# Edge attention of a two-layer graph network: groups of one tile in place of pairs, and another order on ScalarE and VectorE

## The chip, the cores and the metric

The kernel runs on one core of one Trainium2 chip. The metric is the device time of one execution in microseconds (us); the time of a kernel is the median of its runs. The change is compared with the kernel before in its own runs.

## What is computed

The reference is two layers of a graph network over 3,125 nodes of 256 features and 50,000 edges sorted by destination. Each layer has a graph part, a dense mixing part and a part with routed experts. The change touches the graph part of the second layer alone, an attention over the edges that enter a node. Cut to what matters (N is the number of nodes; z and h_s are projections of the nodes):

```python
e = leaky_relu(concat([z[edge_src], z[edge_dst], w]) @ W_att.T, negative_slope=0.01)
m = segment_max(e, edge_dst, num_segments=N)
e_exp = exp(e - m[edge_dst])
denom = segment_sum(e_exp, edge_dst, num_segments=N)
alpha = e_exp / denom[edge_dst]
agg = segment_sum(alpha[:, None] * z[edge_src], edge_dst, num_segments=N)
h_new = relu(where(deg > 0, h_s + agg, h))
return h + h_new
```

## The kernel before, in words

**Tiles, groups and blocks.** The nodes are cut into 25 blocks of R = 125 destinations. The edges are laid out in slots, and 128 slots are a tile. A group is GT1 tiles whose edges all end in the same 125 destinations, so that one accumulation (one matmul result added to one row block of `AGG`) serves a group. With GT1 = 2 the last group of each destination block is padded to 256 slots: `slots` (L40) gives G1 = 220 groups, T1 = 440 tiles. The work goes in blocks of TB = 8 tiles, NB1 = 55 of them, each of GB = 4 groups, halved into two "pairs" of 4 tiles, since one PSUM bank holds the scores of 4 tiles.

**The stage.** Five functions, one for each engine, run the stage between two barriers. They meet only through semaphores.

- POOL, `p_edges1` (L1721): one indirect DMA a tile fetches 128 rows of 258 numbers of `tab1` (features, the source's score, a one for the denominator) into a ring of 32 tiles. From the 33rd tile on it waits until the tile's place has been summed (`e1_sum`).
- VectorE, `v_e1` (L1787), in iteration b: `v1_scores(b)` (L1744, the scores of the 8 tiles), `v1_acc(b-2)` (L1783, one accumulation a group, each behind a drain and the wait for its sum; the numbers of the destination blocks are loaded into registers ahead of it, L879, once every two iterations), `v1_max(b)` (L1751 twice, then seven small operations, the running maximum of each destination and the biases and rescaling factors that follow from it), `v1_prob(b-1)` (L1774 twice, the larger of two exponentials, which is the exponential of the leaky score), `v1_far(b+1)` (L1736, which slot belongs to which destination).
- ScalarE, `a_e1` (L1843): `a1_scores(b)` (L1815, 8 masks `xe`, one a tile), `a1_exp(b-1)` (L1821, the rescaling factors; L1829 and L1830, two exponentials a group, since the bias is a group's), `a1_turned(b-1)` (L1840, two copies from PSUM).
- TensorE, `t_e1` (L1886): `t1_sum(b-2, 1)`, `t1_scores(b)` (L1859, 8 transposes), `t1_turn(b-1)` (L1869, 8 transposes), `t1_sum(b-1, 0)` (L1881, two matmul instructions a tile; a group's tiles add up in one of two PSUM banks, 6 and 7, used in turn, so that the sum of group g waits for the accumulation of group g-2, `e1_acc`).

After its last gather POOL adds a bias to all of `X` (L2247), and the stage ends at a barrier. The stage behind it begins with L2070 on VectorE.

The order of each engine's work is the order in which it is written here; no scheduler moves it. The sum and the bank it goes to:

```python
m = t.matmul(psum[6 + g % 2][0:R, 0:ROW1], Ps[:, j % 2, w * GT1 + k, :], ...
```

and an accumulation:

```python
v.scalar_tensor_tensor(a, a, rsc[:, b % 2, w:w + 1], psum[6 + g % 2][0:R, 0:ROW1], ALU.mult, ALU.add)
```

Of the kernel before, what the change touches and what calls it, by code (L numbers as in the profile page):

```python
# [5 lines left out]
ALU = mybir.AluOpType  # L6
# [5 lines left out]
AX_X = mybir.AxisListType.X  # L12
# [6 lines left out]
R = N // NT  # L19
# [11 lines left out]
TOKS = ((0, 2), (2, 3))  # L31


GT0, GT1 = 1, 2
TB0, RING0 = 8, 16
TB = 8
RING1 = 4
# [50 lines left out]
def gps_kernel(nc, A, out):  # L88
    ctx = ExitStack()
    with ctx:  # L90
# [36 lines left out]
        gblk1 = sb("gblk1", [128, G1], I32)  # L127
# [10 lines left out]
        psum = [ctx.enter_context(nc.psum_tensor(f"bank{b}", [128, 512], F32)) for b in range(8)]  # L138
# [21 lines left out]
        c = Carver(SCR)  # L160
# [19 lines left out]
        c = Carver(WD)  # L180
# [7 lines left out]
        c = Carver(WD)  # L188
# [59 lines left out]
        c = Carver(SCR)  # L248
# [70 lines left out]
        c = Carver(SCR)  # L319
# [89 lines left out]
        c = Carver(SCR)  # L409
# [239 lines left out]
        c = Carver(SCR)  # L649
# [177 lines left out]
        c = Carver(SCR)  # L827
# [66 lines left out]
        c = Carver(SCR)  # L894
# [159 lines left out]
        c = Carver(SCR)  # L1054
# [208 lines left out]
        c = Carver(SCR)  # L1263
# [177 lines left out]
        c = Carver(SCR)  # L1441
# [252 lines left out]


        NB1, GB = T1 // TB, TB // GT1
        ROWS0 = [sum(t % RING0 // 4 == q for t in range(T0)) for q in range(RING1)]
        GS = GT1 * 128
        c = Carver(SCR)
# [11 lines left out]
        rsc = c(2, GB, rows=R)  # L1711
        c = Carver(WD)
        c.at = 2 * ROW1 + 4 * D
        E1 = c(2, 2 * GS, rows=R)
        E2 = c(2, 2 * GS, rows=R)
        Ps = c(2, 2 * GT1, R)

        def scores(b, pair):
            return psum[2 * (b % 2) + pair][0:R, :]
# [12 lines left out]
        def v1_far(v, b):  # L1732

            if b >= 2:
                v.wait_ge(S("e1_x"), TB * (b - 1))
            v.tensor_tensor(far[:, b % 2, :].rearrange("p (k r) -> p k r", k=TB),  # L1736
                            iota[:, 1:R + 1].unsqueeze(1).broadcast_to([128, TB, R]),
                            slots_[:, b * TB:(b + 1) * TB, 0].unsqueeze(2).broadcast_to([128, TB, R]), ALU.not_equal)
# [8 lines left out]
        def v1_max(v, b):  # L1747

            for pair in range(2):
                v.wait_ge(S("e1_dt"), 2 * b + pair + 1)  # L1750
                v.tensor_reduce(gmx[:, b % 2, 2 * pair:2 * pair + 2],  # L1751
                                scores(b, pair).rearrange("p (w e) -> p w e", w=2), AX_X, ALU.max)
            v.drain()
            g, q = slice(b * GB, (b + 1) * GB), b % 2
            after = slice(b * GB + 1, (b + 1) * GB + 1)
            v.tensor_tensor(gmx[:, q, :], gmx[:, q, :], dG[:, g], ALU.add)
            v.drain()
            v.scalar_tensor_tensor(lk[:, q, :], gmx[:, q, :], 0.01, gmx[:, q, :], ALU.mult, ALU.max)
            v.drain()
            v.tensor_tensor_scan(mrun[:, after], blk_new[:, g], lk[:, q, :], mrun[:, b * GB:b * GB + 1],  # L1760
                                 ALU.add, ALU.max)
            v.drain()
            v.tensor_tensor(fall[:, q, :], mrun[:, g], blk_new[:, g], ALU.add)
            v.tensor_tensor(bsA[:, q, :], dG[:, g], mrun[:, after], ALU.subtract)
            v.scalar_tensor_tensor(bsB[:, q, :], dG[:, g], 0.01, mrun[:, after], ALU.mult, ALU.subtract)
            v.drain()
            v.tensor_tensor(fall[:, q, :], fall[:, q, :], mrun[:, after], ALU.subtract).then_inc(S("e1_max"), 1)
# [7 lines left out]

        def v1_acc(v, b, pair, blocks):

            for w in range(2 * pair, 2 * pair + 2):
                g = b * GB + w
                v.drain()  # L1780
                v.wait_ge(S("e1_sum"), g + 1)
                a = turn(AGGW[:, ds(blocks[w], 1), :])
                v.scalar_tensor_tensor(a, a, rsc[:, b % 2, w:w + 1], psum[6 + g % 2][0:R, 0:ROW1], ALU.mult, ALU.add  # L1783
                                       ).then_inc(S("e1_acc"), 1)

        def v_e1(v):

            v.wait_ge(S("a1_dg"), 1)
            v.tensor_copy(dG[:, :], psum[1][0:R, 0:G1])
            v.memset(mrun[:, 0:1], FAR)  # L1790
            v1_far(v, 0)
            for b in range(NB1 + 2):
                if b < NB1:
                    v1_scores(v, b)
                if b >= 2:
                    if b % 2 == 0:
                        n = min(2, NB1 - (b - 2))
                        loaded = load_blocks(gblk1, (b - 2) * GB, n * GB)
                    blocks = loaded[b % 2 * GB:][:GB]
                    v1_acc(v, b - 2, 0, blocks)  # L1800
                    v1_acc(v, b - 2, 1, blocks)
                if b < NB1:
                    v1_max(v, b)
                if 1 <= b <= NB1:
                    v1_prob(v, b - 1)
                if b + 1 < NB1:
                    v1_far(v, b + 1)

        def a1_scores(a, b):
            q = b % 2  # L1810
# [7 lines left out]
        def a1_exp(a, b):  # L1818
            q = b % 2
            a.wait_ge(S("e1_max"), b + 1)  # L1820
            a.activation(rsc[:, q, :], fall[:, q, :], ACT.Exp)  # L1821
            for pair in range(2):
                j = 2 * b + pair
                if j >= 2:
                    a.wait_ge(S("e1_pt"), j - 1)
                for w in range(2):
                    at = slice(w * GS, (w + 1) * GS)
                    u = 2 * pair + w
                    a.activation(E1[:, j % 2, at], scores(b, pair)[:, at], ACT.Exp, bias=bsA[:, q, u:u + 1])  # L1829
                    k = a.activation(E2[:, j % 2, at], scores(b, pair)[:, at], ACT.Exp, bias=bsB[:, q, u:u + 1],  # L1830
                                     scale=0.01)
                k.then_inc(S("e1_exp"), 1)

        def a1_turned(a, b):
            for pair in range(2):
                j = 2 * b + pair
                a.wait_ge(S("e1_pt"), j + 1)
                if j >= 2:
                    a.wait_ge(S("e1_sum"), 2 * (j - 1))
                a.copy(Ps[:, j % 2, :, :], psum[4 + j % 2][:, :].rearrange("p (k r) -> p k r", k=2 * GT1)[:, :, 0:R]  # L1840
                       ).then_inc(S("e1_ps"), 1)

        def a_e1(a):  # L1843

            for b in range(NB1 + 1):
                if b < NB1:
                    a1_scores(a, b)
                if b >= 1:
                    a1_exp(a, b - 1)
                    a1_turned(a, b - 1)  # L1850

        def t1_scores(t, b):
            for pair in range(2):
                if b >= 2:
                    t.wait_ge(S("e1_exp"), 2 * (b - 2) + pair + 1)
                for k in range(2 * GT1):
                    u = pair * 2 * GT1 + k
                    t.wait_ge(S("e1_x"), b * TB + u + 1)
                    j = t.transpose(scores(b, pair)[:, k * 128:(k + 1) * 128], xe[:, b % 2, u, :], ident[:, :])  # L1859
                j.then_inc(S("e1_dt"), 1)  # L1860

        def t1_turn(t, b):
            for pair in range(2):
                j = 2 * b + pair
                t.wait_ge(S("e1_p"), j + 1)
                if j >= 2:
                    t.wait_ge(S("e1_ps"), j - 1)
                for k in range(2 * GT1):
                    m = t.transpose(psum[4 + j % 2][:, k * 128:k * 128 + R], E1[:, j % 2, k * 128:(k + 1) * 128],  # L1869
                                    ident[0:R, 0:R])  # L1870
                m.then_inc(S("e1_pt"), 1)

        def t1_sum(t, b, pair):
            j = 2 * b + pair
            t.wait_ge(S("e1_ps"), j + 1)
            for w in range(2):
                g = 2 * j + w
                if g >= 2:
                    t.wait_ge(S("e1_acc"), g - 1)
                for k in range(GT1):  # L1880
                    m = t.matmul(psum[6 + g % 2][0:R, 0:ROW1], Ps[:, j % 2, w * GT1 + k, :],  # L1881
                                 g1[:, (g * GT1 + k) % (RING1 * TB), :], start=(k == 0), stop=(k == GT1 - 1))
                m.then_inc(S("e1_sum"), 1)
# [582 lines left out]
```

## Time and profile before

| | |
|---|---|
| median of 3 runs | 2984.46 us (2983.94 to 2989.35) |
| the profiled execution, its own time | 2973.07 us |
| its span, first to last instruction | 2971.3 us |
| mean granted TensorE clock | 0.789 |
| busy share of the span | PE 65%, weight load 50%, DVE 46%, ACT 30%, POOL 64% |
| share of the chain that ended last | PE 38%, POOL 22%, DVE 12%, DMA 11%, issue 11% |
| the stage of the change | from about 1838 us to about 2453 us |

The span is from one profiled execution; the runs that give the median were others, and the profiled one's own time lies 11.4 us below their median. A busy share is a mean over many stages with different limits, so what the change is worth is read from its own stage: an engine may be busy 73% of a stage and still set its end, if what is left is a fixed gap between its instructions. In a timeline an entry gives start, length, engine, line and tiles; "x8" merges eight instructions, and the bracket tells how long the engine stood idle before it and who released it. A start to the next start, not the length, is what an instruction costs its engine.

### The profile page before, as it was taken

The page shows a single profiled execution, that of the slowest core. Times are in us where ns is not written, and L with a number is a line of the kernel's source. Part 1 is how long each engine was busy: PE and PEld are TensorE (multiplying, and loading weights), DVE is VectorE, ACT ScalarE, POOL GpSimd, SP SyncE. Part 2 cuts the span into 40 slices and gives each one's busy share as a digit, 9 for nine tenths or more (in the row PEclk, how much of TensorE's full clock was granted, in tenths as well). Part 3 has the DMA queues.
Part 4 walks back from the last instruction along what each step waited for, and adds up shares of the span by engine and source line. Part 5 has one row for each costly group of instructions (what it writes and reads, how often), then busy time and mean ns, then how long its engine had stood idle before and what let it go on. Part 6 is the DMA issues. An engine that isn't in the chain of part 4 may idle for free.

```text
span 2971.3 us, 30388 instructions
## 1 busy us (share of the span) xinstructions
PE 1922.9 (65%) x8147; PEld 1480.2 (50%) x8147; DVE 1369.3 (46%) x2945; ACT 899.1 (30%) x2465; POOL 1915.2 (64%) x1882
## 2 busy tenths in 40 slices
PE   0588980177775555439990786667777656689960
PEld 0356760066653334427770453555555542678860
DVE  7645660157654442620006343566666668611108
ACT  0233320023322221202210342666666640123320
POOL 3777777677777777866766774777777741034430
PEclk6788995578787777559995788788888878589985
DMA  4110000244443332122311001333433450189962
GB/s 155 27 27 2 2 2 1 84 137 141 134 127 100 101 101 31 50 76 92 129 55 47 16 20 45 101 103 103 104 101 104 102 46 18 55 278 326 327 224 108
DMA packets 120067, 282.60 MB, mean 95 GB/s; under 512 B 49686, under 2 KB 61821, under 8 KB 110447
## 3 DMA queue, kind: packets, MB, share of 16 engines
q0 software_dynamic: 75328, 138.94, 18.5%
q1 hardware_dynamic: 43288, 135.52, 13.2%
q10 hardware_dynamic: 1300, 6.40, 0.5%
q8 instruction: 60, 0.98, 0.1%
q14 instruction: 91, 0.75, 0.1%
HBM read 246.60 MB, written 34.13 MB: 94 GB/s over the span
## 4 chain that ended last, share of the span: by engine, by line
PE 38%; POOL 22%; DVE 12%; DMA 11%; issue 11%; DVEq 3%; POOLq 2%; ACT 1%; SPq 0%; ACTq 0%; PEldq 0%
POOL slot L807 19%; PE bank L1881 8%; PE bank L874 6%; DMA SCR<-tab,slots 5%; PE bank L1386 4%; PE bank L1376 4%; PE bank L1869 3%; DMA SCR<-in_L_ffn_w 3%; POOL SCR L842 2%; PE bank L1976 2%; PE bank L1987 2%; POOLq L235 2%; PE bank L1590 2%; PE bank L1595 1%; DMA xnT<-hrow,idxX 1%
## 5 line engine op out<-in xcount | busy, mean ns | idle before, releaser
L807 POOL DMA_INDIRECT slot<-rec,place x782 | 819.8, 1048 | 293.3 <-issue 241.7
L1728 POOL DMA_INDIRECT SCR<-tab,slots x440 | 435.2, 989 | 165.5 <-issue 118.8
L842 POOL DMA_INDIRECT SCR<-tab,slots x416 | 434.8, 1045 | 133.8 <-issue 101.2
L874 PE MATMUL bank<-SCR 128*125 128x256 f32 x832 | 295.0, 516 | 321.5 <-DMA SCR<-tab,slots 291.5
L874 PEld LDWEIGHTS bank<-SCR 128*125 128x125 f32 x832 | 203.8, 258 | 403.0 <-issue 280.9
L890 DVE TENSOR_TENSOR AGG<-AGG,bank 125x256 f32 x416 | 175.3, 421 | 259.0 <-PE bank L874 232.0
L1881 PE MATMUL bank<-SCR,WD 128*125 128x258 f32 x880 | 265.5, 459 | 16.4 <-DVE AGG L1783 15.9
L862 ACT ACTIVATE SCR<-SCR,slots 128x125 f32<-128x125 bf16 x416 | 126.0, 386 | 378.2 <-DVE SCR L850 378.2
L1881 PEld LDWEIGHTS bank<-SCR,WD 128*125 128x125 f32 x880 | 193.4, 233 | 77.6 <-issue 29.6
L1869 PE MATMUL bank<-ident,WD 125*128 125x125 f32 x440 | 101.2, 401 | 167.4 <-DVE WD L1774 167.4
L1783 DVE SCALAR_TENSOR_TENSOR AGG<-AGG,SCR,bank 125x258 f32 x220 | 106.2, 483 | 175.8 <-PE bank L1881 174.3
L1869 PEld LDWEIGHTS bank<-ident,WD 125*128 125x128 f32 x440 | 77.7, 208 | 181.0 <-DVE WD L1774 181.0
L1815 ACT ACTIVATE SCR<-SCR 128x125 f32<-128x125 bf16 x440 | 133.3, 388 | 54.5 <-DVE SCR L1744 54.5
L1943 POOL DMA_INDIRECT xnT<-hrow,idxX x64 | 61.6, 962 | 131.9 <-DVEq L237 110.7
L1954 POOL DMA_INDIRECT yt<-xnT,toX x64 | 63.7, 995 | 125.3 <-DVE xnT L2038 116.5
L2038 DVE TENSOR_TENSOR xnT<-bank,WD 128x256 f32<-128x256 f32 x64 | 27.2, 425 | 243.1 <-PE bank L1987 243.1
L1976 PE MATMUL bank<-xnT,SCR 128*128 128x128 f32 x1024 | 129.4, 280 | 8.7 <-DMA SCR<-in_L_ffn_w 8.3
L1976 PEld LDWEIGHTS bank<-xnT,SCR 128*128 128x128 f32 x1024 | 123.2, 194 | 22.4 <-DMA SCR<-in_L_ffn_w 20.6
L1840 ACT COPY WD<-bank 128x500 f32<-128x500 f32 x110 | 63.3, 575 | 207.2 <-PE bank L1869 207.0
L1987 PE MATMUL bank<-SCR 128*128 128x256 f32 x512 | 120.9, 379 | 0.0
L850 DVE TENSOR_TENSOR SCR<-iota,slots 128x1000 bf16<-128x1000 f32 x52 | 62.1, 1196 | 126.0 <-POOLq L235 124.7
L1436 DVE TENSOR_TENSOR xnT<-bank,xnT 128x256 f32<-128x256 f32 (+1 forms) x32 | 13.6, 424 | 227.8 <-PE bank L1386 227.8
(332 smaller groups left out, 3813.5 us busy)
## 6 DMA issues: line engine op xcount, KB each, us to landing
SCR<-in_L_ffn_w SPq DMA_DIRECT2D x80, 1024.0 KB, 7.7
SCR<-tab,slots POOLq DMA_INDIRECT x856, 2.8
slot<-rec,place POOLq DMA_INDIRECT x782, 2.1
XN<-in_edge_attr SPq DMA_DIRECT2D x48, 256.0 KB, 3.1
hrow<-XN SPq DMA_DIRECT2D x10, 625.0 KB
SCR<-yt ACTq DMA_DIRECT2D x10, 625.0 KB
tab<-SCR SPq DMA_DIRECT2D x25, 126.0 KB
X<-in_x SPq DMA_DIRECT2D x1, 3125.0 KB
```

The source lines that it names most:

```text
L807: p.indirect_dma_start(table, bass.IndirectOffsetOnAxis(ap=place[0:lanes, c:c + 1], axis=0), rec[0:lanes, c, :], None).then_inc(S(f"sent{q ...
L842: p.indirect_dma_start(g0[:, u, :], None, tab0, bass.IndirectOffsetOnAxis(ap=slots_[:, t, 1:2].bitcast(I32), axis=0)).then_inc(S(f"rows_in ...
L862: a.activation(sel[:, t % RING0, :], cmp[:, b % 2, k * R:(k + 1) * R], ACT.Identity, scale=slots_[:, t, 2:3]).then_inc(S("e0_sel"), 1)
L874: t.matmul(psum[2 + n % 4][0:R, 0:D], sel[:, n % RING0, :], g0[:, n % RING0, :], start=True, stop=True).then_inc(S("e0_sum"), 1)
L890: v.tensor_tensor(a, a, psum[2 + n % 4][0:R, 0:D], ALU.add).then_inc(S("e0_acc"), 1)
L1376: j = t.matmul(psum[2 + f % 2][:, 0:m.used], w[:, h, :, f], xgT[:, u, h, 0:m.used], start=(h == 0), stop=(h == 1))
L1728: p.indirect_dma_start(g1[:, t % (RING1 * TB), :], None, tab1, bass.IndirectOffsetOnAxis(ap=slots_[:, t, 1:2].bitcast(I32), axis=0)).then_ ...
L1815: a.activation(xe[:, q, k, :], far[:, q, k * R:(k + 1) * R], ACT.Identity, bias=gs[:, q, k:k + 1], scale=-BIG).then_inc(S("e1_x"), 1)
L1869: m = t.transpose(psum[4 + j % 2][:, k * 128:k * 128 + R], E1[:, j % 2, k * 128:(k + 1) * 128], ident[0:R, 0:R])
L1881: m = t.matmul(psum[6 + g % 2][0:R, 0:ROW1], Ps[:, j % 2, w * GT1 + k, :], g1[:, (g * GT1 + k) % (RING1 * TB), :], start=(k == 0), stop=(k ...
L1976: k = t.matmul(psum[2 + n % 2][:, f * 128:(f + 1) * 128], ewX[:, q, h * F1 + f * 128:h * F1 + (f + 1) * 128], xgTX[:, n % 2, h, :], start= ...
L1987: k = t.matmul(psum[4 + n % 4][:, 0:D], htX[:, n % 2, f, :], ewX[:, q, 2 * F1 + f * D:2 * F1 + (f + 1) * D], start=(f == 0), stop=(f == FC ...
```

## The change

GT1 becomes 1: each tile is its own group, with 416 groups and 416 tiles (52 blocks of 8 tiles and 8 groups). The padding is by 128 slots. Everything that was counted by pairs of groups is counted by GP = GB // 2 groups. The register load is made in every iteration. ScalarE does `a1_exp(b-1)` ahead of `a1_scores(b)`; VectorE does `v1_max(b)` behind `v1_prob(b-1)` and `v1_far(b+1)`.

```diff
-GT0, GT1 = 1, 2
+GT0, GT1 = 1, 1
...
+        GP = GB // 2
...
-                v.tensor_reduce(gmx[:, b % 2, 2 * pair:2 * pair + 2],
-                                scores(b, pair).rearrange("p (w e) -> p w e", w=2), AX_X, ALU.max)
+                v.tensor_reduce(gmx[:, b % 2, GP * pair:GP * (pair + 1)],
+                                scores(b, pair).rearrange("p (w e) -> p w e", w=GP), AX_X, ALU.max)
...
-            for w in range(2 * pair, 2 * pair + 2):
+            for w in range(GP * pair, GP * (pair + 1)):
...
                 if b >= 2:
-                    if b % 2 == 0:
-                        n = min(2, NB1 - (b - 2))
-                        loaded = load_blocks(gblk1, (b - 2) * GB, n * GB)
-                    blocks = loaded[b % 2 * GB:][:GB]
+                    blocks = load_blocks(gblk1, (b - 2) * GB, GB)
                     v1_acc(v, b - 2, 0, blocks)
                     v1_acc(v, b - 2, 1, blocks)
-                if b < NB1:
-                    v1_max(v, b)
                 if 1 <= b <= NB1:
                     v1_prob(v, b - 1)
                 if b + 1 < NB1:
                     v1_far(v, b + 1)
+                if b < NB1:
+                    v1_max(v, b)
...
             for b in range(NB1 + 1):
+                if b >= 1:
+                    a1_exp(a, b - 1)
                 if b < NB1:
                     a1_scores(a, b)
                 if b >= 1:
-                    a1_exp(a, b - 1)
                     a1_turned(a, b - 1)
...
-            for w in range(2):
-                g = 2 * j + w
+            for w in range(GP):
+                g = GP * j + w
```

The other edits put GP for 2, TB // 2 for 2 * GT1 and the new sizes of `E1`, `E2` and `Ps` (which hold the same 512 columns and 4 tiles as before).

VectorE, one iteration of `v_e1` before, from the maxima on (L1751 to L1767 is `v1_max`, L1774 `v1_prob`, L1736 `v1_far`, L1744 `v1_scores`, L879 the register load):

```order
L1751 TENSOR_REDUCE SCR<-bank 125x2 x2
L1756 TENSOR_TENSOR SCR<-SCR 125x4
L1767 TENSOR_TENSOR SCR<-SCR 125x4
L1774 TENSOR_TENSOR WD<-WD 125x512 x2
L1736 TENSOR_TENSOR SCR<-iota,slots 128x1000
L1744 TENSOR_TENSOR SCR<-SCR,slots 128x8
L879 TENSOR_LOAD gblk
L1783 ISA
L1783 SCALAR_TENSOR_TENSOR AGG<-AGG,SCR,bank 125x258
```

The last two rows come four times, and then L1751 again; every second time L879 is absent. The same engine with the change, one line number further down:

```order
L1745 TENSOR_TENSOR SCR<-SCR,slots 128x8
L879 TENSOR_LOAD gblk
L1784 ISA
L1784 SCALAR_TENSOR_TENSOR AGG<-AGG,SCR,bank 125x258
L1775 TENSOR_TENSOR WD<-WD 125x512 x2
L1737 TENSOR_TENSOR SCR<-iota,slots 128x1000
L1752 TENSOR_REDUCE SCR<-bank 125x4 x2
L1757 TENSOR_TENSOR SCR<-SCR 125x8
L1768 TENSOR_TENSOR SCR<-SCR 125x8
```

L1784 comes eight times in a row, with an ISA row (the register arithmetic of its address) ahead of each; the maxima stand last, and their small operations are 8 columns wide. ScalarE, one iteration of `a_e1` before:

```order
L1815 ACTIVATE SCR<-SCR 128x125 x8
L1821 ACTIVATE SCR<-SCR 125x4
L1829 ACTIVATE WD<-bank,SCR 125x256
L1830 ACTIVATE WD<-bank,SCR 125x256
L1840 COPY WD<-bank 128x500 x2
```

L1829 and L1830 come four times in turn. With the change:

```order
L1819 ACTIVATE SCR<-SCR 125x8
L1827 ACTIVATE WD<-bank,SCR 125x128
L1828 ACTIVATE WD<-bank,SCR 125x128
L1813 ACTIVATE SCR<-SCR 128x125 x8
L1838 COPY WD<-bank 128x500 x2
```

The exponentials are half as wide, come eight times in turn, and stand ahead of the masks.

## Rows read from the trace of the kernel before

**Rows 1.** The page: POOL's gathers (count, busy us, mean ns, idle before).
```profile
L1728 POOL DMA_INDIRECT SCR<-tab,slots x440 | 435.2, 989 | 165.5 <-issue 118.8
```
**Rows 2.** Who waited for whom, 1850 to 2460 us (total, times, longest).
```profile
DVE AGG L1783 <- PE bank L1881: 174.3, 215, 3.2
...
POOL SCR L1728 <- issue: 116.4, 382, 0.3
...
DVE SCR L1744 <- DMA SCR<-tab,slots: 23.4, 14, 4.3
```
**Rows 3.** Timeline of VectorE, one iteration at its steady pace.
```profile
2110.07 0.16 DVE L1744 TENSOR_TENSOR SCR<-SCR,slots 128x8 f32<-128x8 f32 x1
2112.21 0.48 DVE L1783 SCALAR_TENSOR_TENSOR AGG<-AGG,SCR,bank 125x258 f32 x1 [1.98 <-PE bank L1881]
...
2114.96 0.48 DVE L1783 SCALAR_TENSOR_TENSOR AGG<-AGG,SCR,bank 125x258 f32 x1 [0.39 <-PE bank L1881]
2115.36 1.28 DVE L1751 TENSOR_REDUCE SCR<-bank 125x2 f32<-125x512 f32 x2
...
2118.01 1.28 DVE L1774 TENSOR_TENSOR WD<-WD 125x512 f32<-125x512 f32 x2
2119.22 1.19 DVE L1736 TENSOR_TENSOR SCR<-iota,slots 128x1000 bf16<-128x1000 f32 x1
2120.33 0.16 DVE L1744 TENSOR_TENSOR SCR<-SCR,slots 128x8 f32<-128x8 f32 x1
```
**Rows 4.** Timeline at 2394 us, where a late gather held the block back.
```profile
2394.33 0.17 DVE L1744 TENSOR_TENSOR SCR<-SCR,slots 128x8 f32<-128x8 f32 x1 [4.27 <-DMA SCR<-tab,slots]
...
2395.15 0.48 DVE L1783 SCALAR_TENSOR_TENSOR AGG<-AGG,SCR,bank 125x258 f32 x1 [0.65 <-issue]
...
2395.78 3.77 PE L1881 MATMUL bank<-SCR,WD 128*125 128x258 f32 x8 [2.96 <-DVE AGG L1783]
2395.85 0.48 DVE L1783 SCALAR_TENSOR_TENSOR AGG<-AGG,SCR,bank 125x258 f32 x1 [0.21 <-issue]
...
2397.98 0.48 DVE L1783 SCALAR_TENSOR_TENSOR AGG<-AGG,SCR,bank 125x258 f32 x1 [1.65 <-PE bank L1881]
...
2399.70 0.48 DVE L1783 SCALAR_TENSOR_TENSOR AGG<-AGG,SCR,bank 125x258 f32 x1 [1.24 <-PE bank L1881]
```
**Rows 5.** Timeline in layer 0, whose groups are of one tile (four banks): an accumulation.
```profile
904.95 0.42 DVE L890 TENSOR_TENSOR AGG<-AGG,bank 125x256 f32 x1 [0.20 <-issue]
```
**Rows 6.** Timeline at the stage's last iterations.
```profile
2446.44 1.29 DVE L1774 TENSOR_TENSOR WD<-WD 125x512 f32<-125x512 f32 x2
...
2448.50 3.89 PE L1881 MATMUL bank<-SCR,WD 128*125 128x258 f32 x16
...
2449.78 0.48 DVE L1783 SCALAR_TENSOR_TENSOR AGG<-AGG,SCR,bank 125x258 f32 x1 [2.05 <-PE bank L1881]
...
2452.53 0.48 DVE L1783 SCALAR_TENSOR_TENSOR AGG<-AGG,SCR,bank 125x258 f32 x1 [0.39 <-PE bank L1881]
```
**Rows 7.** Windows of one iteration: length, busy us (count) by engine, granted clock, DMA share.
```profile
2105.60:2108.40 2.80, 0.00 (x0) 0.00 (x0) 2.42 (x11) 0.55 (x2) 2.19 (x3) 0.97 0.39 114
2108.60:2111.90 3.30, 3.30 (x13) 2.79 (x14) 1.63 (x3) 2.02 (x6) 2.56 (x3) 0.54 0.33 86
```
**Rows 8.** Timeline of ScalarE: the masks of a block and one of its eight exponentials.
```profile
2110.93 2.42 ACT L1815 ACTIVATE SCR<-SCR 128x125 f32<-128x125 bf16 x8
...
2113.71 0.46 ACT L1830 ACTIVATE WD<-bank,SCR 125x256 f32<-125x256 f32 x1
```
**Rows 9.** Timeline of the stage's head and of its end on POOL.
```profile
1849.54 0.17 DVE L1744 TENSOR_TENSOR SCR<-SCR,slots 128x8 f32<-128x8 f32 x1 [10.20 <-DMA SCR<-tab,slots]
...
1870.50 0.17 DVE L1744 TENSOR_TENSOR SCR<-SCR,slots 128x8 f32<-128x8 f32 x1 [1.60 <-DMA SCR<-tab,slots]
...
2406.90 13.67 POOL L2247 TENSOR_TENSOR X<-X,g2b 125x6400 f32<-125x6400 f32 x1
2407.90 12.71 DVE L1744 TENSOR_TENSOR SCR<-SCR,slots 128x8 f32<-128x8 f32 x1 [1.85 <-DMA SCR<-tab,slots]
```

More of the change, by code:

```diff
@@ L1713, in gps_kernel @@
         c.at = 2 * ROW1 + 4 * D
-        E1 = c(2, 2 * GS, rows=R)
-        E2 = c(2, 2 * GS, rows=R)
-        Ps = c(2, 2 * GT1, R)
+        E1 = c(2, GP * GS, rows=R)
+        E2 = c(2, GP * GS, rows=R)
+        Ps = c(2, TB // 2, R)
         def scores(b, pair):
@@ L1825, in a1_exp @@
                     a.wait_ge(S("e1_pt"), j - 1)
-                for w in range(2):
+                for w in range(GP):
                     at = slice(w * GS, (w + 1) * GS)
-                    u = 2 * pair + w
+                    u = GP * pair + w
                     a.activation(E1[:, j % 2, at], scores(b, pair)[:, at], ACT.Exp, bias=bsA[:, q, u:u + 1])
@@ L1838, in a1_turned @@
                 if j >= 2:
-                    a.wait_ge(S("e1_sum"), 2 * (j - 1))
-                a.copy(Ps[:, j % 2, :, :], psum[4 + j % 2][:, :].rearrange("p (k r) -> p k r", k=2 * GT1)[:, :, 0:R]
+                    a.wait_ge(S("e1_sum"), GP * (j - 1))
+                a.copy(Ps[:, j % 2, :, :], psum[4 + j % 2][:, :].rearrange("p (k r) -> p k r", k=TB // 2)[:, :, 0:R]
                        ).then_inc(S("e1_ps"), 1)
@@ L1855, in t1_scores @@
                     t.wait_ge(S("e1_exp"), 2 * (b - 2) + pair + 1)
-                for k in range(2 * GT1):
-                    u = pair * 2 * GT1 + k
+                for k in range(TB // 2):
+                    u = pair * (TB // 2) + k
                     t.wait_ge(S("e1_x"), b * TB + u + 1)
@@ L1867, in t1_turn @@
                     t.wait_ge(S("e1_ps"), j - 1)
-                for k in range(2 * GT1):
+                for k in range(TB // 2):
                     m = t.transpose(psum[4 + j % 2][:, k * 128:k * 128 + R], E1[:, j % 2, k * 128:(k + 1) * 128],
@@ L1875, in t1_sum @@
             t.wait_ge(S("e1_ps"), j + 1)
-            for w in range(2):
-                g = 2 * j + w
+            for w in range(GP):
+                g = GP * j + w
                 if g >= 2:
```

## The prediction, made before the changed kernel ran

> **What bounds the kernel now.** I read the page first, then the stage's waits, then the timeline of one iteration, then the places where one engine ran with nothing to wait for.
>
> The page's rows of POOL say that a gather takes 0.99 us [rows 1], and the waits say that before 382 of them POOL stood idle by 0.30 us (116.4 / 382) with nothing to wait for [rows 2]. So POOL issues a tile every 1.29 us, never stops, and a block of 8 tiles costs it 10.3 us. That alone would make POOL the bound. But VectorE's iteration from one L1744 to the next is 2120.33 - 2110.07 = 10.26 us [rows 3] and mostly without a wait for data: only 14 waits for a gather, 23.4 us in all [rows 2]. What it waits for is TensorE's sums, 174.3 us over 215 waits [rows 2]. So two things of nearly the same length run side by side: POOL's gathers, and a loop that passes L1774 (DVE), L1869 (PE), L1840 (ACT), L1881 (PE), L1783 and L1751 (DVE). Taking gathers away pays only if the loop gets no longer for a block; that is the question here.
>
> **What is taken away.** 24 gathers, 24 x 1.29 = 31 us of POOL, and three of 55 iterations of the loop (3 x 10.26 = 31 us). With them go 3 x 16 matmul instructions and as much of everything that is done by the tile or block.
>
> **What is added on VectorE.** I add up one iteration from start to start, with no wait in it:
> - L1744 to the first accumulation 0.82 us (2394.33 to 2395.15), where the register load stands between them [rows 4]. Before, it is made every second time and lies under the wait of 1.98 us for TensorE [rows 3]; with the change it comes every time and that cover is gone, since the first sums are then long done. The whole 0.82 counts.
> - Accumulations: 8 instead of 4. Where nothing held them they came 0.70 us apart (2395.15, 2395.85): 0.48 of work and 0.21 of drain, wait and address [rows 4]. Layer 0, whose groups are of one tile already, shows the same 0.20 us between them, with 0.42 of work [rows 5]. From the last to the next operation 0.40 us [rows 3]. 7 x 0.70 + 0.40 = 5.3 us.
> - The two L1774 1.21, L1736 1.11, the two L1751 and the seven small operations behind them 2.65 us (2115.36 to 2118.01) [rows 3]. The maxima read the same 512 columns. The small operations are 8 columns wide in place of 4; L1744, also 8 wide, takes 0.16 us, no more than the shortest there is, so I add nothing.
>
> Together 0.82 + 5.3 + 1.21 + 1.11 + 2.65 = **11.1 us**, and 52 of these are already as much as 55 of 10.5. This is VectorE's floor, and it is above POOL's 10.3. The bound moves from the gathers to VectorE.
>
> **What TensorE adds to it.** A group's sum waits for the accumulation two groups earlier, since there are two banks. At the full clock two tiles take 0.87 us (0.39 of VectorE's wait and the 0.48 before it), so one takes 0.43 [rows 3]. From the start of the first group's matmuls to its accumulation 1.28 us pass, so the way from TensorE to VectorE costs 1.28 - 0.87 = 0.41 [rows 6]; the way back from the end of an accumulation, 2395.63, to the matmul at 2395.78 costs 0.15 [rows 4]. Round: 0.15 + 0.43 + 0.41 + 0.48 = 1.47 us for two groups, against 1.40 on VectorE. After the first two, that is 3 rounds x 0.07 = 0.2 us more: **11.3 us**.
>
> At the low clock two tiles take 1.72 us (2397.98 to 2399.70) and the way over is 2397.98 - 2395.78 - 1.72 = 0.48 [rows 4]: 0.15 + 0.86 + 0.48 + 0.48 = 1.97 us for two groups, 0.25 more for each accumulation. In the kernel before TensorE stands idle for 2.8 us and more while VectorE does L1751 to L1774, and then gets 0.54 of the full clock for 3.3 us, over L1869 and into the sums [rows 7]. With the change TensorE has done the first two sums about 2.4 us after L1774 (L1869, L1840, two sums and the ways between) and next works when the first accumulation is done: 1.11 + 2.65 + 0.82 + 0.48 + 0.15 = 5.2 us after it. It stands idle for about 2.8 us, as before, so I expect the clock to fall about once an iteration as before; but what comes next is now the accumulations. If 3.3 us at the low clock fall on them, that is 3.3 / 0.98 = 3.4 accumulations of 0.25 us, 0.8 us. The iteration is no multiple of what it was, so it won't always fall there; I take three quarters, 0.6 us. An iteration is then **11.9 us**, between 11.1 (VectorE alone) and 13.3 (the floor with TensorE 11.3, and all 8 accumulations at the low clock, 2.0).
>
> **What costs nothing.** ScalarE: 16 exponentials of 128 columns for 8 of 256. A wide one is 0.46 us long, and at worst a narrow one costs the 0.30 us (2.42 / 8) of a mask of 125 columns, 16 x 0.30 = 4.8 [rows 8]. They now start as soon as the maxima are done and their result is needed after the accumulations, 0.82 + 5.3 = 6.1 us later, so 1.3 us stay free. The masks follow by 4.8 + 2.4 = 7.2 us; TensorE's transposes L1859 are then late for nobody, as the maxima come 6.1 + 1.2 + 1.1 = 8.4 us after the start. If that cover went, each us of it would come on the path. POOL waits before each gather in place of each second one; before, gathers with and without the wait stood the same 0.30 us apart. The single wide operations (copy and matmul of 416 columns for 220) cost some tenths once.
>
> **The stage.** First two iterations, paced by gathers as before: 1870.50 - 1849.54 = 21.0 us [rows 9]. Then 50 x 11.9 = 595. The last two: 0.65 for the load, 8 accumulations 5.5, from L1774 to the first accumulation 2449.78 - 2446.44 = 3.3 [rows 6], 7 x 0.74 + 0.48 = 5.7: 15.2 us. POOL's addition L2247, during which VectorE's L1744 stood for 12.71 us [rows 9]: POOL is by then a full ring ahead, and VectorE is the bound, so I leave 12.7 in. Sum 643.9. Before, the same stretch is 2453.01 - 1849.54 = 603.5 us [rows 6, 9]. **+40.4 us**, against the profiled execution 2973.1 + 40.4 = 3013.5. The runs shown have a median 11.4 us above the profiled one; I take that as the same for both kernels: 2984.5 + 40.4, **3025 us**.
>
> The reorder by itself I cost at nothing: in a loop bound by VectorE's own work the sum of the operations is the same in any order; what it does is to keep exponentials and masks off that path.
>
> **A rule on the addition.** The row shows an operation with two inputs in SBUF, L1744, held for 12.71 of POOL's 13.67 us [rows 9]. The Trainium skill, SBUF — State Buffer, "SBUF: two separate sides", says that a VectorE operation with two SBUF inputs and a GpSimd operation that reads SBUF exclude each other for the whole instruction. The row agrees. By the same rule an accumulation, with one input in PSUM, would run on. That is the third rival.
>
> **The rivals.**
> - *POOL stays the bound* (faster). If accumulations came closer than about 0.58 us, 8 of them would cost 7 x 0.58 + 0.40 = 4.5 and an iteration 10.3 us or less, and the gathers would set the end: 440 - 416 = 24 fewer, 31 us, 2984.5 - 31 = 2953 us. For it: POOL shows no wait worth the name. Against it: 0.70 and 0.62 us where nothing held them [rows 4, 5]. The Trainium skill, VectorE: DVE Perf Modes, "The DRAIN you can't avoid", says that a semaphore between operations costs nothing extra. By that an accumulation would cost the 0.40 us that it costs ahead of L1751, an iteration would be 0.82 + 8 x 0.40 + 4.97 = 9.0 us of VectorE, and the result would be this 2953; the rows with the drain, wait and address between them show 0.20 more. Chance 0.08.
> - *Only VectorE's floor* (no change). TensorE's way over is hidden and the clock stays up, since sums are spread over more time: 50 x 11.1 = 555, stage 603.9, +0.4, 2985 us. Against it: two banks only. Chance 0.09.
> - *The addition falls beside accumulations* and takes 5.5 us less: 3020 us. Against it: it starts about 1 us after the last sum of a block, when VectorE turns to L1774, which has two SBUF inputs. Chance 0.04.
> - *The clock stays low through the accumulations*: 13.3 us an iteration, stage 714, +110, 3095 us. For it: sums in pieces with pauses after each. Against: 0.86 of 0.98 us would be work at that clock, and in the kernel before such a stretch brings the clock back. Chance 0.08.
> - The forecast has 0.71. That the change doesn't do what it says is no case here: the lists of instructions show 416 gathers and eight accumulations a block.
>
> **The numbers.** A measurement can tell about 0.2%, 6 us. Faster 0.08 is the first rival, same 0.09 the second; the rest, 0.83, is slower. The range leaves out the first rival, most of the fourth and part of the forecast's own edges: from the floor, 2986, to 12.6 us an iteration, 2984.5 + 40.4 + 50 x 0.7 = 3060.
>
> **What would show it.** In the profile after: about 11.9 us from L1745 to L1745; L1784 416 times, 0.70 to 0.98 us apart; no wait of L1745 for gathers after the head; POOL's gathers waiting for TensorE's L1880 from the middle of the stage on, by 1 to 2 us a block; a stage of about 644 us. If POOL's gaps stay at 0.30 us to the end, or accumulations stand closer than 0.58 us, I am wrong.

## Result and the profile after

| | before | after |
|---|---|---|
| median | 2986.9 us (2983.94 to 2992.93, 4 runs) | 3058.2 us (3050.91 to 3061.21, 4 runs) |
| ratio, with its 95% interval | | 1.0236 [1.0222, 1.0251] |
| the profiled execution | 2973.1 us | 3061.2 us |
| the stage, first L1744 or L1745 to the end of the last accumulation | 603.5 us | 675.8 us |
| one iteration at a steady pace | 10.3 us | 12.0 to 13.0, mean 12.5 us |

The change costs 71.3 us; 3025 us was forecast, so the result lies 33 us above the forecast and 1.8 us under the upper end of the range. The stage alone is 675.8 - 603.5 = 72.3 us longer, which is the whole difference of the medians. The stages before it differ by up to 20 us from one execution to the next (this stage began between 1848.7 and 1868.3 us in the traces of this study, with the same code ahead of it; of the 88.1 us between the two profiled executions 14.9 lie there), so below I compare stages first and medians second.

The page after, gathers and accumulations, answers to [rows 1]:

```profile
L1729 POOL DMA_INDIRECT SCR<-tab,slots x416 | 412.9, 993 | 256.4 <-PE bank L1880 128.4
...
L1784 DVE SCALAR_TENSOR_TENSOR AGG<-AGG,SCR,bank 125x258 f32 x416 | 200.8, 483 | 183.5 <-PE bank L1880 135.9
```

POOL, which before stood idle for no more than some 0.30 us ahead of a gather, now stands idle 138 times until TensorE's sums have freed a place in the ring, 0.93 us each (128.4 / 138, the usual 0.30 in it): the gathers no longer set the pace. The waits of 1830 to 2560 us, answering to [rows 2], say who does:

```profile
PE bank L1880 <- DVE AGG L1784: 179.5, 58, 17.5
...
DVE AGG L1784 <- PE bank L1880: 135.9, 295, 2.1
POOL SCR L1729 <- PE bank L1880: 128.4, 138, 3.1
```

TensorE waits for an accumulation 58 times, about once a block and 2.8 us each without the longest; VectorE waits for a sum 295 times, 0.46 us each (135.9 / 295). Of these, 0.21 us stand ahead of an accumulation in any case, so what is really held is 135.9 - 295 x 0.21 = 74 us, or 1.4 us a block. The timeline of VectorE and TensorE shows one block, against [rows 3]:

```profile
2219.32 1.14 PE L1880 MATMUL bank<-SCR,WD 128*125 128x258 f32 x4
...
2222.56 0.17 DVE L1745 TENSOR_TENSOR SCR<-SCR,slots 128x8 f32<-128x8 f32 x1 [0.17 <-issue]
2223.40 0.48 DVE L1784 SCALAR_TENSOR_TENSOR AGG<-AGG,SCR,bank 125x258 f32 x1 [0.67 <-issue]
2223.94 5.49 PE L1880 MATMUL bank<-SCR,WD 128*125 128x258 f32 x12 [3.48 <-DVE AGG L1784]
2224.09 0.48 DVE L1784 SCALAR_TENSOR_TENSOR AGG<-AGG,SCR,bank 125x258 f32 x1 [0.21 <-issue]
2225.30 0.48 DVE L1784 SCALAR_TENSOR_TENSOR AGG<-AGG,SCR,bank 125x258 f32 x1 [0.73 <-PE bank L1880]
2226.16 0.48 DVE L1784 SCALAR_TENSOR_TENSOR AGG<-AGG,SCR,bank 125x258 f32 x1 [0.38 <-PE bank L1880]
2227.27 0.48 DVE L1784 SCALAR_TENSOR_TENSOR AGG<-AGG,SCR,bank 125x258 f32 x1 [0.63 <-PE bank L1880]
2228.13 0.48 DVE L1784 SCALAR_TENSOR_TENSOR AGG<-AGG,SCR,bank 125x258 f32 x1 [0.38 <-PE bank L1880]
2229.14 0.48 DVE L1784 SCALAR_TENSOR_TENSOR AGG<-AGG,SCR,bank 125x258 f32 x1 [0.52 <-PE bank L1880]
2229.82 0.48 DVE L1784 SCALAR_TENSOR_TENSOR AGG<-AGG,SCR,bank 125x258 f32 x1 [0.20 <-issue]
2230.22 1.29 DVE L1775 TENSOR_TENSOR WD<-WD 125x512 f32<-125x512 f32 x2
...
2235.26 0.16 DVE L1745 TENSOR_TENSOR SCR<-SCR,slots 128x8 f32<-128x8 f32 x1
```

TensorE makes the first two sums at 2219.32 and then has no bank for the third: it stands idle for 3.48 us, until the first accumulation has freed one. That idle time lies in the middle of the chain of sums. Behind it two accumulations take 1.97 us (2225.30 to 2227.27, and 2226.16 to 2228.13), which is the round that the prediction worked out for the low clock; five in a row stand behind 0.38 to 0.73 us of idle time in place of 0.21, and only the last one is back at 0.68. The whole iteration is 2235.26 - 2222.56 = 12.7 us. From the start of the third sum on, 2223.94 to 2228.80 us, the granted clock is 0.50, the lower of its two levels (1.2 of 2.4 GHz); over the middle of the stage, 1950 to 2370 us, it is 0.79 (columns: length, busy us of PE, PEld, DVE, ACT, POOL, granted clock, DMA share, GB/s):

```profile
2223.94:2228.80 4.86, 4.86 (x10) 2.78 (x11) 2.41 (x5) 4.86 (x19) 2.24 (x3) 0.50 0.18 51
...
1950.00:2370.00 420.00, 297.31 (x1084) 186.13 (x1083) 287.79 (x703) 262.00 (x908) 267.18 (x270) 0.79 0.32 85
```

POOL's addition came when VectorE was at the small operations of the maxima:

```profile
2483.93 14.27 DVE L1759 SCALAR_TENSOR_TENSOR SCR<-SCR 125x8 f32<-125x8 f32 x1
2484.50 13.66 POOL L2246 TENSOR_TENSOR X<-X,g2b 125x6400 f32<-125x6400 f32 x1
```

### The profile page after: what moved, and what is told of

Its sections match the earlier page's. It is cut to its first block, busy times and chain, and to the rows that moved or that the text cites. A ratio compares the mean times of both kernels' runs of the same rounds, so it can differ in the third digit from the quotient of the medians.

```text
span 3059.4 us, 31242 instructions
## 1 busy us (share of the span) xinstructions
PE 1988.8 (65%) x8051; PEld 1444.9 (47%) x8051; DVE 1454.3 (48%) x3102; ACT 947.9 (31%) x2824; POOL 1900.2 (62%) x1858
## 3 DMA queue, kind: packets, MB, share of 16 engines
q1 hardware_dynamic: 43288, 135.45, 12.9%
## 4 chain that ended last, share of the span: by engine, by line
PE 34%; POOL 21%; DVE 16%; issue 11%; DMA 10%; DVEq 4%; POOLq 2%; ACT 1%; SPq 0%; ACTq 0%; PEldq 0%
POOL slot L807 18%; PE bank L1880 9%; PE bank L874 5%; DMA SCR<-tab,slots 5%; PE bank L1386 4%; PE bank L1376 4%; DMA SCR<-in_L_ffn_w 3%; POOL SCR L842 2%; DVE AGG L1784 2%; PE bank L1975 2%; PE bank L1986 2%; DVE SCR L1752 2%; POOLq L235 2%; DVE SCR L1737 2%; PE bank L1590 1%
## 5 line engine op out<-in xcount | busy, mean ns | idle before, releaser
L1729 POOL DMA_INDIRECT SCR<-tab,slots x416 | 412.9, 993 | 256.4 <-PE bank L1880 128.4
L842 POOL DMA_INDIRECT SCR<-tab,slots x416 | 439.0, 1055 | 133.9 <-issue 99.1
L874 PE MATMUL bank<-SCR 128*125 128x256 f32 x832 | 301.9, 525 | 320.3 <-DMA SCR<-tab,slots 277.8
L1880 PE MATMUL bank<-SCR,WD 128*125 128x258 f32 x832 | 344.4, 566 | 183.9 <-DVE AGG L1784 179.5
L1880 PEld LDWEIGHTS bank<-SCR,WD 128*125 128x125 f32 x832 | 183.6, 260 | 329.8 <-DVE AGG L1784 279.5
L1784 DVE SCALAR_TENSOR_TENSOR AGG<-AGG,SCR,bank 125x258 f32 x416 | 200.8, 483 | 183.5 <-PE bank L1880 135.9
L1828 ACT ACTIVATE WD<-bank,SCR 125x128 f32<-125x128 f32 x416 | 173.4, 417 | 0.0
L1827 ACT ACTIVATE WD<-bank,SCR 125x128 f32<-125x128 f32 x416 | 169.9, 408 | 0.0
L1376 PE MATMUL bank<-xnT,SCR 128*128 128x489 f32 x256 | 109.0, 585 | 11.8 <-DMA xnT<-in_L_ffn_b 10.1
```

The costliest lines, as they stand in the source:

```text
L842: p.indirect_dma_start(g0[:, u, :], None, tab0, bass.IndirectOffsetOnAxis(ap=slots_[:, t, 1:2].bitcast(I32), axis=0)).then_inc(S(f"rows_in ...
L874: t.matmul(psum[2 + n % 4][0:R, 0:D], sel[:, n % RING0, :], g0[:, n % RING0, :], start=True, stop=True).then_inc(S("e0_sum"), 1)
L1376: j = t.matmul(psum[2 + f % 2][:, 0:m.used], w[:, h, :, f], xgT[:, u, h, 0:m.used], start=(h == 0), stop=(h == 1))
L1729: p.indirect_dma_start(g1[:, t % (RING1 * TB), :], None, tab1, bass.IndirectOffsetOnAxis(ap=slots_[:, t, 1:2].bitcast(I32), axis=0)).then_ ...
```

## Experiments

What had to be found was the 31.9 us by which the stage is longer than the 643.9 us of the forecast. An iteration was 0.6 us over the forecast, 50 x 0.6 = 30 us of it. My theory was that the clock is low through nearly all accumulations of a block and that the order has no part in it; the rival was the order itself.

All results together. The stage is from each trace, first L1744 or L1745 to the end of the last accumulation; the clock is that granted from 1950 to 2370 us; each ratio is to runs of the kernel before on the same chip. The iteration is the usual one up to POOL's addition.

| kernel | stage, us | iteration, us | clock | median, us | ratio [95% interval] |
|---|---|---|---|---|---|
| before | 603.5 | 10.3 | 0.83 | 2986.9 | |
| after | 675.8 | 12.5 | 0.79 | 3058.2 | 1.0236 [1.0222, 1.0251] |
| single tiles, old order | 637.3 | 10.8 to 12.7, mean 11.9 | 0.83 | 3015.0 | 1.0101 [1.0085, 1.0118] |
| pairs, new order | 600.6 | 9.8 to 11.0 | 0.89 | 2977.8 | 0.9975 [0.9965, 0.9986] |
| after, zero matmuls | 616.5 | 11.0 to 11.5, six of 12.1 to 12.3 | 0.98 | 2995.7 | 1.0034 [1.0020, 1.0048] |
| after, early load | 640.7 | 11.8 | 0.84 | 3023.9 | 1.0144 [1.0120, 1.0168] |
| after, three banks | 608.3 | 11.0 to 11.5 | 0.89 | 2989.2 | 1.0017 [1.0005, 1.0028] |
| after, no addition | 661.5 | as after | 0.80 | 3031.0 | 1.0168 [1.0146, 1.0189] |
| after, all three | 601.4 | 10.5, nine of 11.8 to 13.3 | 0.97 | 2978.5 | 0.9985 [0.9975, 0.9995] |
| old order, banks and load | 689.3 | 12.9 | 0.77 | 3072.9 | 1.0304 [1.0286, 1.0321] |
| after, zero matmuls and load | 585.4 | 10.6 | 1.00 | 2966.0 | 0.9949 [0.9936, 0.9963] |

**Single tiles in the old order.** The grouping alone:

```diff
+                if b < NB1:
+                    v1_max(v, b)
                 if 1 <= b <= NB1:
                     v1_prob(v, b - 1)
                 if b + 1 < NB1:
                     v1_far(v, b + 1)
-                if b < NB1:
-                    v1_max(v, b)
...
-                if b >= 1:
-                    a1_exp(a, b - 1)
                 if b < NB1:
                     a1_scores(a, b)
                 if b >= 1:
+                    a1_exp(a, b - 1)
                     a1_turned(a, b - 1)
```

> Groups of one tile, but both engines in the order of the kernel before (maxima ahead of the exponentials' maximum on VectorE, masks ahead of exponentials on ScalarE). Theory (VectorE's own work and its hand-over with TensorE set the iteration): the same operations in another order, 3058 us within 15. Rival (the reorder is what costs, since the maxima now stand last and ScalarE starts late): 3058 falls by 30 us or more, towards 3025. Second rival (the reorder is what keeps exponentials off the path): it rises by 30 us or more, as 16 exponentials of 0.25 us would come behind the masks.

The stage took 637.3 us, 38.5 less than with the new order. So the theory that the order costs nothing fell. Its timeline shows where the low clock goes in this order:

```profile
2205.89 1.29 DVE L1775 TENSOR_TENSOR WD<-WD 125x512 f32<-125x512 f32 x2
...
2206.63 1.83 PE L1867 MATMUL bank<-ident,WD 125*128 125x125 f32 x8 [3.06 <-DVE WD L1775]
...
2208.29 6.26 PE L1879 MATMUL bank<-SCR,WD 128*125 128x258 f32 x16
2209.67 0.48 DVE L1784 SCALAR_TENSOR_TENSOR AGG<-AGG,SCR,bank 125x258 f32 x1 [1.31 <-PE bank L1879]
...
2210.51 0.48 DVE L1784 SCALAR_TENSOR_TENSOR AGG<-AGG,SCR,bank 125x258 f32 x1 [0.35 <-PE bank L1879]
...
2211.19 0.48 DVE L1784 SCALAR_TENSOR_TENSOR AGG<-AGG,SCR,bank 125x258 f32 x1 [0.20 <-issue]
```

TensorE is idle for about as long, 3.06 us, but ahead of the transposes L1867. These take 1.83 us in place of the 1.25 of the new order, the first sums take their part, and by the third accumulation the spacing is back at 0.68 us. Most of the price is paid once: L1775 to the first accumulation is 3.78 us, where VectorE's own work would be 1.21 + 1.11 + 0.82 = 3.14, and the second accumulation comes 0.84 us behind the first in place of 0.69. 11.1 + 0.64 + 0.15 = 11.9 us an iteration, which is the mean measured.

**Pairs in the new order.** The same swap of calls, in the kernel before:

> The kernel before (groups of two tiles, 440 tiles) with the new order alone on VectorE and ScalarE. Theory, as the run with the old order changed it (the order decides whether TensorE's low clock falls on its transposes or between the sums that the accumulations wait for): only two groups wait behind the low clock here, 1.72 us each for 0.87, and VectorE has 8.1 us of own work in an iteration, so it comes to 10 to 10.5 us and the gathers set the end: within 10 us of the kernel before. Rival (the new order costs what it costs with single tiles, whatever the groups): 40 us slower than before.

The stage is 600.6 us and the ratio 0.9975: a little faster than before. VectorE now waits for gathers 37 times in place of 14, that is, it has caught up with POOL:

```profile
DVE AGG L1783 <- PE bank L1882: 104.1, 113, 2.0
DVE SCR L1744 <- DMA SCR<-tab,slots: 67.0, 37, 10.2
```

The order costs only together with single tiles. My reading is that in pairs the two banks hold the four tiles of half a block, so that the round has slack; no run isolates this, and the gathers, at 10.3 us a block, would hide a small cost of the order here.

**Two zero matmuls in TensorE's idle time.** They go to a free bank of the scores, ahead of the third sum, and change no result (each is two instructions in the trace):

```diff
                 g = GP * j + w
+                if w == 2 and pair == 0:
+                    for d in range(2):
+                        t.matmul(psum[2 * (b % 2) + d % 2][:, :], zeros[:, 0:128], zeros[:, :],
+                                 start=True, stop=True)
                 if g >= 2:
```

> The changed kernel with two matmuls of zeros (512 columns, 0.86 us each at the full clock) that write a free score bank where TensorE stands idle for 3.5 us in an iteration, ahead of the third sum. Theory (1.2 us of an iteration of 12.5 are the low clock on the sums): the clock stays up over the accumulations, 50 x about 0.9, 3058 falls by 45 us to about 3013 (2995 to 3030), and the mean granted clock in the stage rises from 0.78 to over 0.9. Rival (the clock is not it, TensorE's time is): 52 x 1.7 us more work on TensorE leaves the time unchanged or raises it, up to +88 us.

```profile
2205.35 0.16 DVE L1745 TENSOR_TENSOR SCR<-SCR,slots 128x8 f32<-128x8 f32 x1
...
2206.14 0.48 DVE L1784 SCALAR_TENSOR_TENSOR AGG<-AGG,SCR,bank 125x258 f32 x1 [0.62 <-issue]
...
2206.68 4.21 PE L1884 MATMUL bank<-SCR,WD 128*125 128x258 f32 x12 [1.38 <-DVE AGG L1784]
2206.83 0.48 DVE L1784 SCALAR_TENSOR_TENSOR AGG<-AGG,SCR,bank 125x258 f32 x1 [0.21 <-issue]
...
2207.52 0.48 DVE L1784 SCALAR_TENSOR_TENSOR AGG<-AGG,SCR,bank 125x258 f32 x1 [0.21 <-PE bank L1884]
...
2208.21 0.48 DVE L1784 SCALAR_TENSOR_TENSOR AGG<-AGG,SCR,bank 125x258 f32 x1 [0.21 <-PE bank L1884]
```

TensorE does more work and the stage is 59 us shorter: the idle time before the third sum is 1.38 us in place of 3.48, the clock granted 0.98, and the accumulations 0.69 us apart. The usual iteration is 11.0 us, VectorE's floor of the prediction (11.1). Six iterations (between 1990 and 2409 us) still take 12.1 to 12.3 us, and these are the ones in which the clock fell: it is 0.86 in each of the six and 1.00 in their neighbours. One of them and the next, and the waits of 1830 to 2560 us:

```profile
2069.30:2081.40 12.10, 10.12 (x36) 5.89 (x36) 8.61 (x23) 7.79 (x27) 8.98 (x10) 0.86 0.37 100
2081.40:2092.30 10.90, 9.29 (x36) 5.40 (x36) 8.44 (x22) 7.68 (x27) 7.14 (x8) 1.00 0.33 86
...
DVE AGG L1784 <- PE bank L1884: 80.1, 308, 2.4
```

Less the 0.21 us that stand there in any case, accumulations are held 80.1 - 308 x 0.21 = 15 us in place of 74, and the 59 us between the two are what the stage lost. So the low clock in the middle of the sums is the cause of the 1.4 us an iteration that lie above the floor, and not some other cost of single tiles.

**Three banks for the sums.** The third comes from the turned probabilities, which keep one:

```diff
-psum[6 + g % 2]   (sum and accumulation)
+psum[5 + g % 3]
-psum[4 + j % 2]   (turned probabilities)
+psum[4]
-                if g >= 2:
-                    t.wait_ge(S("e1_acc"), g - 1)
+                if g >= 3:
+                    t.wait_ge(S("e1_acc"), g - 2)
```

> The changed kernel with three banks for the sums (the turned probabilities share one bank). Theory (the round of two banks makes an accumulation cost 0.98 us at the low clock and 0.74 at the full one): with three, TensorE works ahead, 0.86 and 0.70 us, so an iteration loses about 0.9 of its 1.4 us of waits, 50 x 0.9, 3058 falls by 45 us to about 3013 (2995 to 3030). Rival (the waits come from TensorE's work itself at the low clock, banks don't matter): 0 to 10 us.

The stage is 608.3 us, 67.5 shorter, and the median 2989.2, below the range expected. A block in which the clock is low over the sums (2128.30 to 2131.60 us, 0.50 granted):

```profile
2123.21 0.62 PE L1868 MATMUL bank<-ident,WD 125*128 125x125 f32 x4 [0.76 <-ACT WD L1838]
...
2127.34 4.45 PE L1880 MATMUL bank<-SCR,WD 128*125 128x258 f32 x10 [2.21 <-DVE AGG L1784]
...
2128.30:2131.60 3.30, 3.30 (x8) 2.48 (x8) 2.30 (x5) 3.30 (x14) 2.48 (x3) 0.50 0.30 80
...
2131.09 0.48 DVE L1784 SCALAR_TENSOR_TENSOR AGG<-AGG,SCR,bank 125x258 f32 x1 [0.38 <-PE bank L1880]
```

Three sums are done before the first accumulation. The five behind them take 4.45 us, 0.89 each, slower than VectorE's 0.69; but with three in stock the wait reaches only the last two accumulations (0.38 us of idle time at 2131.09, 0.36 at the next). The third bank does not make a slow TensorE fast enough, it hides a short slow stretch. The run changes two things at once: the idle time ahead of the later sums is also shorter (2.21 us here) and the clock 0.89 in place of 0.79, and how much of the 67.5 us belongs to each is not separated. Both repairs reach nearly the same pace, and both remove the same wait.

**The register load ahead of the maxima.**

```diff
                 if b >= 2:
-                    blocks = load_blocks(gblk1, (b - 2) * GB, GB)
                     v1_acc(v, b - 2, 0, blocks)
                     v1_acc(v, b - 2, 1, blocks)
...
                 if b + 1 < NB1:
                     v1_far(v, b + 1)
+                if 1 <= b <= NB1:
+                    blocks = load_blocks(gblk1, (b - 1) * GB, GB)
                 if b < NB1:
                     v1_max(v, b)
```

> The changed kernel with the register load moved ahead of the maxima, while L1737 still runs. Theory (VectorE is the bound): from L1745 to the first accumulation 0.82 falls to about 0.4 us, 50 x 0.4, 3058 falls by 20 us to 3038 (3030 to 3045). Rival (TensorE or ScalarE sets the iteration, VectorE waits anyway): less than 5 us.

From L1745 to the first accumulation it is now 0.37 us; in the block shown of the changed kernel it was 0.84:

```profile
2080.28 0.16 DVE L1745 TENSOR_TENSOR SCR<-SCR,slots 128x8 f32<-128x8 f32 x1
2080.65 0.48 DVE L1784 SCALAR_TENSOR_TENSOR AGG<-AGG,SCR,bank 125x258 f32 x1 [0.21 <-issue]
```

Over the whole stage the median of this distance is 0.37 us for 0.79: 0.42 us, 50 x 0.42 = 21 us, and the stage fell by 35.1, the median to 3023.9, below the range expected. The remainder goes with the clock (0.84 for 0.79): the first accumulation comes earlier, so TensorE's idle time is shorter (a median of 2.75 us in place of 3.12). I did not separate this part by a run of its own.

**Without POOL's addition.**

```diff
             p_edges1(p)
-            p.tensor_tensor(X[:, :, :], X[:, :, :], bc(boutb[0:R, :]), ALU.add)
```

> The changed kernel without POOL's addition of the bias to X behind its last gather (the output bias of the mixing part is left out of X). Theory (the addition holds a VectorE operation with two SBUF inputs for its whole length, and VectorE is the bound): 14 us less, 3044. Rival (the addition is hidden, POOL being ahead by a ring): less than 4 us.

The output then lacks this bias; the work of the stage is otherwise the same. The stage is 14.3 us shorter, 675.8 - 661.5, which is L1759's 14.27. The median fell by 27, more than the 14 expected. Between the two profiled executions, 31.1 us apart, 15.7 lie ahead of the stage, which began at 1848.7 us here and at 1864.5 in the changed kernel, behind the same code; so I take the 14.3 for the addition and the rest for the difference of executions.

**All three repairs.** The zero matmuls, the early load and the three banks together:

> The changed kernel with all three repairs: zeros in TensorE's idle time, the load ahead of the maxima, three banks. Theory: what is left is VectorE's own work, 11.1 - 0.4 = 10.7 us an iteration, so the three gains do not add up (62 + 34 + 69 would be 165): 50 x 10.7 + 20.6 + 15 + 14.3 = 585 us for the stage against 675.8, 3058 - 91 = 2967 us (2960 to 2980), some 15 us faster than the kernel before. Rival (the gathers at 10.3 us or ScalarE's masks and exponentials come next and hold it): 2985 or more.

At 2978.5 us it is within the range, but not evenly: most iterations take 10.5 us, and nine 11.8 to 13.3. One of these:

```profile
1931.87 1.06 PE L1869 MATMUL bank<-ident,WD 125*128 125x125 f32 x4 [0.76 <-ACT WD L1839]
...
1934.45 3.13 PE L1880 MATMUL bank<-zeros 128*128 128x512 f32 x4
...
1938.16 0.48 DVE L1784 SCALAR_TENSOR_TENSOR AGG<-AGG,SCR,bank 125x258 f32 x1 [2.86 <-PE bank L1885]
```

The shared bank makes the second four transposes wait 0.76 us for ScalarE's copy L1839, the sums are late, the zero matmuls then run at the low clock (3.13 us in place of 1.88), and the third accumulation waits 2.86 us behind them.

**Old order, with three banks and early load.** The same edits on single tiles in the old order, the load behind L1737:

> Single tiles in the order of the kernel before, with three banks and the load behind L1737. Theory: in this order the low clock falls on L1867 and the first sums, which VectorE waits for once; from L1775 to the first accumulation about 3.5 us are needed and VectorE has 2.7 us of work there, so 0.8 us are left as a wait, 10.7 + 0.8 = 11.5 at worst, and 3015 falls by about 20 us to 2995 (2980 to 3000). Rival (the order without fill is as good as the new one with it): 2970 or less.

The expectation failed: 3072.9 us, the slowest of all. In the old order the transposes are on the path from L1775 to the first accumulation, and the shared bank puts them in series with the copies (L1775 starts at 2205.27):

```profile
2206.07 1.09 PE L1868 MATMUL bank<-ident,WD 125*128 125x125 f32 x4 [3.79 <-DVE WD L1775]
...
2207.92 1.07 PE L1868 MATMUL bank<-ident,WD 125*128 125x125 f32 x4 [0.76 <-ACT WD L1839]
2208.78 5.62 PE L1880 MATMUL bank<-SCR,WD 128*125 128x258 f32 x16
...
2210.01 0.48 DVE L1784 SCALAR_TENSOR_TENSOR AGG<-AGG,SCR,bank 125x258 f32 x1 [2.15 <-PE bank L1880]
```

L1775 to the first accumulation is 4.74 us in place of 3.78, and the clock granted in the middle of the stage is 0.77. 52 x 0.96 = 50 us of the 52 by which the stage is longer than with single tiles in the old order alone, so the early load gave nothing that shows. The same wait of 0.76 us for the copy stands in the run with three banks too, but there TensorE is idle for 2.2 us behind it. A bank taken from one user lies off the path in one order and costs 1 us a block in the other.

**Zero matmuls and early load, with the banks as they were.**

> Single tiles in the new order, with the two zero matmuls in TensorE's idle time and the register load ahead of the maxima, but with the two banks for sums and the two for turned probabilities as they were. Theory (what the fill and the load took away were two separate things: the low clock on the accumulations, and 0.4 us of load in each iteration; the three banks add nothing once the clock is up, and their shared bank for turned probabilities is what made some iterations of the run with all three 12 to 13 us): 11.0 - 0.4 = 10.6 us an iteration, stage 21 + 50 x 10.6 + 15 + 13 = 579 to 602 us, and the run 2960 to 2980, no slower than the run with all three. Rival A (with two banks the round TensorE to VectorE still holds accumulations back, and the third bank is needed): 11.0 to 11.3 us an iteration, 2985 to 3000. Rival B (the odd long iterations come from somewhere else and stay): as the run with all three, 2978, with iterations of 12 to 13 us among those of 10.5. What it shows: the waits of the accumulations for sums, and how many iterations are over 11.5 us.

```profile
2157.38 1.88 PE L1880 MATMUL bank<-zeros 128*128 128x512 f32 x4
...
2159.68 3.53 PE L1885 MATMUL bank<-SCR,WD 128*125 128x258 f32 x10 [0.43 <-DVE AGG L1784]
```

TensorE's idle time before the third sum is 0.43 us, the clock granted 1.00, and from the fourth iteration to POOL's addition none is over 11.2 us; the usual one is 10.6. The stage is 585.4 us and the median 2966.0, the fastest version of the study, 0.5% below the kernel before. Rival B of this run is out, so the edit that shares the bank was what made the iterations of the run with all three uneven. Here the single tiles are worth something at last: 52 x 10.6 = 551 us against 55 x 10.3 = 567, and the stage is 18 us shorter than before. Pairs with the same repairs were not run.

## Why the prediction missed by 33 us

The sign, the place and the move of the bound were forecast. Two steps were not right, one a size and one a cost put at nothing; both are about where TensorE's low clock falls, and the size hung on them.

- *The bound moves from POOL to VectorE:* shown. POOL waits 128.4 us for sums, 2.5 a block, and L1745 waits for gathers only in the first three iterations.
- *VectorE's floor of 11.1 us:* shown by the zero matmuls, 11.0 in an iteration without a fall of the clock. Its parts are in the rows: 0.79 to the first accumulation in the median (0.82 forecast), accumulations 0.69 apart (0.70). The Trainium skill, VectorE: DVE Perf Modes, "The DRAIN you can't avoid", says that a semaphore costs nothing extra; read as the prediction's first rival reads it, an accumulation would have cost the 0.40 us of the rows. The 0.20 us or more of idle time ahead of every accumulation, now 416 times, stand against that for this sequence of drain, wait and address; which of the three costs them no run separates.
- *The round through two banks, 1.47 us at the full clock and 1.97 at the low one:* the second shown to the hundredth. The first is not: with the clock up the accumulations stand 0.69 apart, 1.38 us a round, so TensorE's way was hidden and the 0.2 us of the sum that went with it was nothing.
- ***What the clock adds, 0.6 us: the term that was mis-sized.*** An iteration was 12.5 us where 11.9 was forecast, so the clock took 1.4 us above the 11.1. The prediction let 3.3 us at the low clock [rows 7] fall on 3.4 accumulations in three iterations of four. In fact it falls on every block: 2 to 6 of the accumulations behind a block's first, 4.6 in the mean, stand behind more than 0.3 us of idle time (5 in the block shown, 2225.30 to 2229.14), and no iteration after the head is under 12.0 us. The idle time that was worked out as 2.8 us is 3.48 in that block. Work in small pieces with waits between them stayed at the low clock for some 5 us, from 2223.94 to about 2229. Why it stayed low for longer than the 3.3 us of [rows 7] no run isolates. The rival of 13.3 us, which was given 0.08, bounded it from above; the truth lies between the two.
- ***"The reorder by itself I cost at nothing": the step that failed.*** It costs 38.5 us of stage together with single tiles. The step also contradicts the prediction's own sum, in which the 0.6 us come from the low clock falling on the accumulations "now", that is, in the new order. The sum of VectorE's operations is indeed the same in any order. What the order moves is TensorE's idle time: in the old one ahead of the transposes, which take the slow stretch in one piece, in the new one between the second and the third sum, ahead of six sums that VectorE waits for one by one.
- *ScalarE free, the wide copy free:* no row speaks against it; ScalarE's L1819 waits for L1768 51 times, 142.7 us in all (1830 to 2560 us).
- *POOL's addition, 12.7 us:* 14.3 measured. It met L1759, with two SBUF inputs, and not an accumulation. L1759, 0.17 us long otherwise, ends with POOL's operation of 13.66 us, at 2498.2. That the two exclude each other for the whole instruction is the rule of the Trainium skill, SBUF — State Buffer, "SBUF: two separate sides", as in [rows 9], and the row agrees; that L1759 is recorded as starting 0.57 us ahead of POOL's operation is not explained by it.

The change as a whole: the single tiles cost 637.3 - 603.5 = 33.8 us of stage, and the order on top of them 38.5; together 72.3.

## What to carry to other kernels

Count what a group costs whatever its size before making groups smaller: 24 tiles of padding were worth 31 us of gathers, and 196 more accumulations of 0.69 us are 135 us on an engine that had little slack. A reorder that leaves every engine's sum of work alone can still cost, if it moves a producer's idle time into the middle of a chain of short handovers: ask of each order which work comes right behind the idle stretch, and whether someone waits for it piece by piece. Where such a stretch can't be moved, useless work in it, or one more buffer behind it, gives the time back; but ask of that buffer who had it before.

## What the runs showed of the hardware

- Four matmul instructions of 512 zero columns (1.88 us) in an idle stretch of 3.5 us raised the clock granted in the middle of the stage from 0.79 to 0.98, and the stage lost 59 us while TensorE did more.
- The register load L879 costs 0.42 us between L1745 and an accumulation that uses the registers (0.79 us without other work between them, 0.37 with the load moved ahead of the maxima), and nothing visible where other VectorE work stands between.
- The accumulation's own price hardly moved in eleven kernels: 0.48 us of work and, where no sum was late, 0.20 to 0.22 of gap.
